# Quaternion memory laid out by component, with paired additions and a later fold of the last lane

## The edit

Keys, values, products and sums are held as four planes, one for each component (partition x 4 x 128), where the component was the innermost index. A product is one multiplication of 2048 elements by two broadcast inputs and six additions or subtractions of 256 elements (two planes each), where it was four multiplications of 512 and twelve additions of 128. For the second product the key is conjugated in place first. VectorE's second products of lanes 0 and 1 wait for two sums, the third lane for all four; TensorE takes the sums in the order 0, 1, 3, 2 (before: 0, 3, 1, 2). The normalised lanes go to the key's buffer in the original order of features. The folds of the last lane (three chunks) come after the output products.

```diff
-        for j in both:
-            for a in range(4):
-                ins = eng.tensor_tensor(prod[j % 2][:, a, :, :], rep(q1[j][:, :, a], 2, 4), q2[j], ALU.mult)
-            n[j] = c.mark(ins)
-        for step in range(3):
-            for j in both:
-                c.wait(n[j])
-                for r in range(4):
-                    a = order[r][step + 1]
-                    first = prod[j % 2][:, order[r][0], :, r ^ order[r][0]] if step == 0 else out[j][:, :, r]
-                    ins = eng.tensor_tensor(out[j][:, :, r], first, prod[j % 2][:, a, :, r ^ a],
-                                            ALU.add if sign(a, r) > 0 else ALU.subtract)
+    for j in L:
+        n[j] = c.mark(eng.tensor_tensor(prod[j % 2], rep(q1[j], 2, 4), rep(q2[j], 1, 4), ALU.mult))
+    for a in range(1, 4):
+        for j in L:
+            c.wait(n[j])
+            for sign, op in ((1, ALU.add), (-1, ALU.subtract)):
+                r = [i for i in range(4) if SIGN[a][i] == sign]
+                total = planes(prod[j % 2][:, 0], *r) if a == 1 else planes(out[j], *r)
+                ins = eng.tensor_tensor(planes(out[j], *r), total, planes(prod[j % 2][:, a], r[0] ^ a, r[1] ^ a), op)
+def conjugate(eng, key):
+    return eng.tensor_scalar(key[:, 1:4, :], key[:, 1:4, :], -1.0, None, ALU.mult)
...
-        key = [k.tmp(f"key{j}", [P, NQ, 4]) for j in L]
+        key = [k.tmp(f"key{j}", [P, 4, NQ]) for j in L]
...
+        LATE = fold.GROUPS
...
-                for j in (0, last, *L[1:last]):
+                for j in (*L[0:2], last, *L[2:last]):
...
-                folds(fold.vo_from, fold.chunks)
-                pe.wait_ge(S["folded"], fold.chunks)
+                folds(fold.vo_from, fold.chunks - LATE)
+                pe.wait_ge(S["folded"], fold.chunks - LATE)
...
+                folds(fold.chunks - LATE, fold.chunks)
+                pe.wait_ge(S["folded"], fold.chunks)
                 tail.tensor(pe)
...
-                dve.tensor_tensor(key[j][:, :, :], key[j][:, :, :], rep(n2[j][:, :], 2, 4),
+                dve.tensor_tensor(key[j][:, :, :], key[j][:, :, :], rep(n2[j][:, :], 1, 4),
...
-                quaternion_product(dve, c, front, [val[j][:, :, :] for j in L], kq, prod, bound, False, done=S["bound"])
-                dve.wait_ge(S["memory"], len(L))
-                memory = [ps[j][:, 0, :].rearrange("p (q c) -> p q c", c=4) for j in L]
-                n = quaternion_product(dve, c, front, memory, kq, prod, bound, True)
+                quaternion_product(dve, c, front[0:2], values, kq, prod, bound, S["bound"])
+                dve.wait_ge(S["bound"], 2)
+                quaternion_product(dve, c, front[2:], values, kq, prod, bound, S["bound"])
+                dve.wait_ge(S["bound"], len(front))
+                for j in front:
+                    conjugate(dve, key[j]).then_inc(S["conjugated"], 1)
+                dve.wait_ge(S["conjugated"], len(front))
+                dve.wait_ge(S["memory"], 2)
+                quaternion_product(dve, c, front[0:2], memory, kq, prod, bound, S["retrieved_dve"])
+                dve.wait_ge(S["retrieved_dve"], 2)
+                dve.wait_ge(S["memory"], len(L))
+                quaternion_product(dve, c, front[2:], memory, kq, prod, bound, S["retrieved_dve"])
```

More of the change, by code:

```diff
@@ L1719 @@
 SIGN = [[1, 1, 1, 1], [-1, 1, -1, 1], [-1, 1, 1, -1], [-1, -1, 1, 1]]
[L1722 to L1728, removed]
-    for r in range(4):
-        terms = sorted(range(4), key=lambda a: -sign(a, r))
-        assert sign(terms[0], r) > 0
-        order[r] = terms
-    n = {}
[L1734 to L1739, removed]
-            else:
-                c.wait(n[L[first_lane - 1]])
-        for j in both:
-            for a in range(4):
-                ins = eng.tensor_tensor(prod[j % 2][:, a, :, :], rep(q1[j][:, :, a], 2, 4), q2[j], ALU.mult)
-            n[j] = c.mark(ins)
-        for step in range(3):
-            for j in both:
-                c.wait(n[j])
-                for r in range(4):
-                    a = order[r][step + 1]
-                    first = prod[j % 2][:, order[r][0], :, r ^ order[r][0]] if step == 0 else out[j][:, :, r]
-                    ins = eng.tensor_tensor(out[j][:, :, r], first, prod[j % 2][:, a, :, r ^ a],
-                                            ALU.add if sign(a, r) > 0 else ALU.subtract)
[L1754 to L1758, removed]
@@ new lines, in planes, with quaternion_product @@
+def planes(ap, a, b):
+    step = b - a
+    stop = b + 1 if step > 0 else (b - 1 if b > 0 else None)
+    return ap[:, a:stop:step, :]
+def quaternion_product(eng, c, L, q1, q2, prod, out, done):
+    n = {}
+    for j in L:
[7 more added lines that the diff above has]
+                ins = eng.tensor_tensor(planes(out[j], *r), total, planes(prod[j % 2][:, a], r[0] ^ a, r[1] ^ a), op)
+            if a < 3:
+                n[j] = c.mark(ins)
+            else:
+                ins.then_inc(done, 1)
@@ L1842, in l1_quaternion @@
     NQ = NT * D // 4
-    S = k.signals("kv_ps key_in val_in sq norm2 root normed folding folded zeros spaced bound bound_pool retrieved memory memory_in n n_ps nT y "
+    S = k.signals("conjugated conjugated_pool retrieved_dve kv_ps key_in val_in sq norm2 root normed folding folded zeros spaced bound bound_pool retrieved memory memory_in n n_ps nT y "
                   "step pool_step" + LN_SIGNALS + TAIL_SIGNALS)
@@ L1848, in l1_quaternion @@
         st = [k.tmp(f"stats{j}", [P, NT, 10]) for j in L]
-        key = [k.tmp(f"key{j}", [P, NQ, 4]) for j in L]
-        val = [k.tmp(f"val{j}", [P, NQ, 4]) for j in L]
-        sq = [k.tmp(f"sq{j}", [P, NQ, 4]) for j in L]
+        key = [k.tmp(f"key{j}", [P, 4, NQ]) for j in L]
+        val = [k.tmp(f"val{j}", [P, 4, NQ]) for j in L]
+        sq = [k.tmp(f"sq{j}", [P, 4, NQ]) for j in L]
         n2 = [k.tmp(f"n2{j}", [P, NQ]) for j in L]
@@ L1854, in l1_quaternion @@
         inv = [k.tmp(f"inv{j}", [P, NQ]) for j in L]
-        bound = [k.tmp(f"bound{j}", [P, NQ, 4]) for j in L]
-        room = lambda group, a: k.group[group][:, a * 4 * T:(a + 1) * 4 * T].rearrange("p (a q c) -> p a q c", a=4, c=4)
+        bound = [k.tmp(f"bound{j}", [P, 4, NQ]) for j in L]
+        room = lambda group, a: k.group[group][:, a * 4 * T:(a + 1) * 4 * T].rearrange("p (a c n) -> p a c n", a=4, c=4)
         prod = [room("L1wo", 0), room("L1wo", 1)]
         pool_prod = [room("L3", 0)] * 2
-        nT = [v[:, :, :].rearrange("p q c -> p (q c)") for v in sq]
-        yT = [v[:, :, :].rearrange("p q c -> p (q c)") for v in val]
+        nT = [v[:, :, :].rearrange("p c n -> p (c n)") for v in sq]
+        normed = [v[:, :, :].rearrange("p c n -> p (c n)") for v in key]
+        yT = [v[:, :, :].rearrange("p c n -> p (c n)") for v in val]
         half_bias = w["bo1_row"]
@@ L1866, in tiles, with in_order @@
         def tiles(ap):
-            return ap.rearrange("p (t q) c -> p t (q c)", t=NT)
+            return ap.rearrange("p c (t q) -> p t c q", t=NT)
+        def in_order(ap):
+            return ap.rearrange("p t (q c) -> p t c q", c=4)
+        LATE = fold.GROUPS
         fold_bank = lambda n: ps[n % len(L)][:, 1, :]
@@ L1899, in _ @@
                         pe.wait_ge(S["bound"], j + 1)
-                    b = tiles(bound[j][:, :, :])
-                    pe.matmul(ps[j][:, 0, :], w["tri"], b.rearrange("p t n -> p (t n)"), start=True, stop=False)
+                    pe.matmul(ps[j][:, 0, :], w["tri"], bound[j][:, :, :].rearrange("p c n -> p (c n)"), start=True, stop=False)
+                    b = bound[j][:, :, :].rearrange("p c (t q) -> p c t q", t=NT)
+                    sums = ps[j][:, 0, :].rearrange("p (c t q) -> p c t q", c=4, t=NT)
                     for t in range(NT - 1):
-                        ins = pe.matmul(ps[j][:, 0, (t + 1) * P:], w["ones"], rep(b[:, t, :], 1, NT - 1 - t),
+                        ins = pe.matmul(sums[:, :, t + 1:, :], w["ones"], rep(b[:, :, t, :], 2, NT - 1 - t),
                                         start=False, stop=(t == NT - 2))
@@ L1914, in _ @@
                         for t in range(NT):
-                            ins = pe.transpose(ps[i][:, 1, t * P:(t + 1) * P], tiles(bound[i][:, :, :])[:, t, :],
+                            ins = pe.transpose(ps[i][:, 1, t * P:(t + 1) * P],
+                                               normed[i][:, t * P:(t + 1) * P],
                                                w["ident"])
@@ L1937, in _, with keep @@
                 act.activation(fold.spaced_ctx, k.ctxT_all[:, :, :], ACT.Copy).then_inc(S["spaced"], 1)
[L1938 to L1945, removed]
+                def keep(a, b):
+                    for n in range(a, b):
+                        act.wait_ge(S["folding"], n + 1)
+                        fold.keep(act, n, fold_bank(n)).then_inc(S["folded"], 1)
+                keep(0, fold.vo_from)
+                act.wait_ge(S["memory"], 3)
```

(36 more changed lines are left out.)

## What the kernel has to compute

```python
def quat_mul(q1, q2):
    r = r1 * r2 - i1 * i2 - j1 * j2 - k1 * k2
    i = r1 * i2 + i1 * r2 + j1 * k2 - k1 * j2
    j = r1 * j2 - i1 * k2 + j1 * r2 + k1 * i2
    k = r1 * k2 + i1 * j2 - j1 * i2 + k1 * r2

key, value = x @ Wk.T + bk, x @ Wv.T + bv      # features 4q..4q+3 are one quaternion
key = key / norm(key)                          # of each quaternion
memory = cumulative sum over positions of quat_mul(value, key)
retrieved = quat_mul(memory, conjugate(key))
x = layernorm(x + layernorm(retrieved / position) @ Wo.T + bo)
```

## Where the time went without the edit

| | before |
|---|---|
| median of 3 runs | 911.49 us (911.1 to 929.35) |
| the profiled execution: its own time | 910.84 us |
| its span (slowest core) | 909.0 us |
| VectorE busy | 531.3 us (58%) |
| TensorE busy | 677.6 us (75%) |
| GpSimd busy | 289.7 us (32%) |

### Profiler output for the unedited kernel

The page is one execution under the profiler, slowest core; times in us unless marked ns, Lnnn a source line. Parts: engine busy times, 40 slices in busy tenths (PEclk is TensorE's granted clock), DMA queues, the critical chain, the costliest instruction groups (busy, mean ns, idle before and its releaser), DMA issues. The chain is left out here.

```text
span 909.0 us, 11134 instructions; the slowest of 8 cores (902.1 to 909.0 us)
## 1 busy us (share of the span) xinstructions
PE 677.6 (75%) x3732; PEld 484.4 (53%) x3732; DVE 531.3 (58%) x1541; ACT 319.8 (35%) x734; POOL 289.7 (32%) x329
## 2 busy tenths in 40 slices
PE   4689997697769769997499554275797697589772
PEld 2565543585647745553379544253576465347541
DVE  1866542455698978874551379736544566482444
ACT  2344444342331238775023230032542122225332
POOL 2950100211276125553090149415000335300130
PEclk9878998698869879999599765585899599599685
DMA  8203000000000033000000040003200020100000
GB/s 225 80 1 81 13 1 0 2 1 0 1 0 1 1 110 133 1 1 1 0 1 1 24 163 0 0 1 114 24 1 1 19 61 30 30 1 2 1 0 7
DMA packets 14141, 25.74 MB, mean 28 GB/s; under 512 B 2964, under 2 KB 11060, under 8 KB 13060
## 3 DMA queue, kind: packets, MB, share of 16 engines
q1 hardware_dynamic: 13348, 23.50, 9.3%
q0 software_dynamic: 736, 1.53, 0.5%
HBM read 20.23 MB, written 2.68 MB: 25 GB/s over the span
## 5 line engine op out<-in xcount | busy, mean ns | idle before, releaser
L299 POOL TENSOR_TENSOR stats<-stats,minus_half 128x4 f32<-128x4 f32 (+2 forms) x45 | 43.4, 981 | 298.4 <-DVE stats L273 193.5
L2238 POOL TENSOR_TENSOR prob<-prob,inv 128x385 f32<-128x385 f32 (+1 forms) x48 | 41.9, 873 | 45.2 <-DVE inv L2218 45.1
L1201 DVE TENSOR_REDUCE nmax<-psum 128x4 f32<-128x308 f32 x64 | 28.7, 474 | 27.5 <-PE psum L1027 25.6
L2111 PE MATMUL psum<-QK,XT 128*128 128x385 f32 (+1 forms) x96 | 42.4, 532 | 1.8 <-POOL prob L2232 1.4
L2135 PE MATMUL psum<-pT,in_L2w 128*128 128x512 f32 (+1 forms) x80 | 40.4, 593 | 0.0
L1653 PE MATMUL psum<-h_parts,signs 128*128 128x512 f32 x160 | 39.8, 402 | 0.7 <-ACT XT L439 0.7
L1161 ACT ACTIVATE in_L2w<-psum 128x512 f32<-128x512 f32 (+1 forms) x48 | 28.0, 595 | 32.1 <-PE psum L1059 31.6
L2210 DVE TENSOR_REDUCE nmax<-psum 128x5 f32<-128x385 f32 (+1 forms) x48 | 27.8, 579 | 16.8 <-PE psum L2111 16.8
L1695 DVE SCALAR_TENSOR_TENSOR h_parts<-psum,h_parts 128x512 fp32r<-128x512 f32 x32 | 21.1, 686 | 24.2 <-ACT h_parts L1676 24.2
L1653 PEld LDWEIGHTS psum<-h_parts,signs 128*128 128x128 f32 x160 | 30.4, 192 | 7.9 <-ACT XT L439 1.0
L2121 PEld LDWEIGHTS psum<-in_const,prob 128*128 128x128 f32 x160 | 19.8, 141 | 23.9 <-issue 16.0
(11 more groups left out here) (634 smaller groups left out, 1944.7 us busy)
## 6 DMA issues: line engine op xcount, KB each, us to landing
in_L2w<-in_L2w_dram SPq DMA_DIRECT2D x2, 2048.0 KB, 12.8
query_parts<-q_half SPq DMA_DIRECT2D x32, 64.0 KB, 2.0
in_L1wi<-in_L1wi_dram SPq DMA_DIRECT2D x1, 2048.0 KB, 10.0
in_L1wo<-in_L1wo_dram SPq DMA_DIRECT2D x1, 2048.0 KB, 15.8
in_L1wi<-b_rows SPq DMA_DIRECT2D x1, 2048.0 KB, 9.1
in_L<-in_L_dram SPq DMA_DIRECT2D x1, 1988.0 KB, 11.2
in_L<-in_L_dram SPq DMA_DIRECT2D x1, 1280.0 KB, 18.9
in_L<-in_L_dram SPq DMA_DIRECT2D x1, 1028.0 KB, 13.9
```

Source lines behind the costliest of these rows:

```text
L299: pool.tensor_tensor(st[j][0:n_rows, 0:tiles, 9], st[j][0:n_rows, 0:tiles, 8], k.half[0:n_rows, 0:tiles], ALU.pow).then_inc(S["ln_rs"], 1)
L1201: dve.tensor_reduce(nmax[j % 2][:, t, HG * g:HG * g + HG], bank(n % 2)[:, 0:SC].rearrange("p (h n) -> p h n", n=CTX), AX.X, ALU.max, negat ...
L2111: pe.matmul(scored(u), XT[j][:, t * P:(t + 1) * P], QK[:, FIRST[hg]:FIRST[hg + 1], j, :], start=True, stop=True).then_inc(S["scores"], 1)
L2238: pool.tensor_tensor(prob[u % R], prob[u % R], rep(inv[u % R], 2, CTX), ALU.mult).then_inc(S["norm"], 1)
```

## A guess before measuring

VectorE was taken to set the end from first product to layer normalisation: 28 + 5 + 4.5 + 1.3 = 39 us, 12.5 shorter, with 1 us charged for late folds. Forecast 900 us, likeliest between 894 and 906.

## Measured

Run time went down by 1.1%.

The changed kernel takes 901.26 us (median of 6 runs, 900.29 to 902.26) where the kernel before takes 911.27: a ratio of 0.9889, 95% interval 0.9876 to 0.9903, or 10 us. The prediction of 900 us, between 894 and 906, holds the time.

A forecast was written before the change was run, and what follows sets the result against it.

The forecast's parts named there:

- VectorE sets the end from the first product to the layer normalisation; the 51.8 us there become 39: Between first product and layer normalisation, VectorE sets the end, idling about 3 us of 51.8; the stretch becomes 12.5 us shorter.
- 28 + 5 + 4.5 + 1.3: Predicted stretch in us: VectorE's six products, extra in the first two multiplications, extra in the additions, conjugations; given as 39.
- A lane's product takes 4.7 us: One lane's product on VectorE: 2.2 us for the 2048-element multiplication plus six additions of 256 at 0.41, 4.7 in all.
- Elements hardly change; instructions do: Where the change acts, element counts hardly change but instruction counts do; an addition of 256 was interpolated at 0.41 us.
- VectorE pays double beside GpSimd: 5 us more in the first two multiplications, 4.5 more in the additions: While GpSimd works its own lane, VectorE's doubled price stays, adding 5 and 4.5 us, except for multiplications that read PSUM.
- The 2.52 us wait goes: VectorE's 2.52 us wait for the memory sums disappears, since lanes 0 and 1 start on their own sums.
- The conjugations add 1.3 us: Conjugating the keys for the second products adds 1.3 us to VectorE's stretch before the layer normalisation.
- Nine chunks of folds start some 8 us earlier and end ahead of the normalised lanes: TensorE's first nine fold chunks need 17 us, start some 8 us earlier and still end ahead of the normalised lanes.
- The three late folds overrun the wait for the final normalisation and cost 1 us: The last three fold chunks, 5.6 us, go into TensorE's 5.04 us wait for the final normalisation; 1 us is charged.
- The strongest way to a slower end, 920 us: GpSimd's long instructions double VectorE's price in all six products: stretch grows 6 us, folds 3, kernel 920; no separate chance given.

## Review

### Why the prediction was right, and where its steps missed

The kernel went from 911.3 to 901.3 us, where 900 was forecast.

The main cause of the measured outcome is that VectorE's quaternion products got cheaper, above all their additions, and merging them in pairs is enough for it. With only the merged multiplication, the paired additions and the conjugation put into the kernel before, old layout and all, it took 897.2 us against 911.18 on the same chip, and the stretch between the key normalisation and the layer normalisation fell from 56.6 to 44.6 us; in the changed kernel it is 44.8. One lane's product, with GpSimd idle, fell from 6.48 to 4.68 us, 1.6 of it in the additions. VectorE computes six such products, two for each of three lanes (a lane is one of the core's four sequences; GpSimd computes the fourth); at this gain each they would make 10.8 of the 11.8 us, an estimate, since some of them run beside GpSimd. The planes alone, with the additions not merged, brought most of it too: 47.5 us. Merging and planes are two cures for the same cost, and together they gain hardly more than merging alone.

Point by point:

- *VectorE sets the end from the first product to the layer normalisation; the 51.8 us there become 39.* Right: they became 37.3 (median of the cores). The forecast took 12.5 us off for it, where its own terms, 28 + 5 + 4.5 + 1.3 = 38.8, give 13.0. The whole stage went from 102.6 to 92.7 us.
- *A lane's product takes 4.7 us.* Right: 4.68, with 2.29 for the multiplication (2.2 was taken) and 0.39 for an addition of 256 elements (0.41). The 0.41 is partly luck: it was drawn between a multiplication of 512 elements and an addition of 128 at 0.31 us, whose price was high for its stride and not for being an instruction. The reason given, fewer instructions, is half of it. With contiguous planes and still twelve additions, an addition of 128 elements fell from 0.327 to 0.229 us; with the old layout and pairs, 256 elements took the same 0.39 as on planes. What is dear is taking one float out of every four; two out of every four cost nothing extra. The Trainium skill, SBUF — State Buffer, Door 1, has a rule for it: SBUF has 16-byte lines, which are four floats, and full bandwidth takes "≥2 hits per line to absorb SRAM access latency". By that rule, pairs within a quaternion run at full rate, and the traces agree: 0.39 us for 256 elements in either layout.
- *Elements hardly change; instructions do.* This step failed. Outside the products the layout was put at nothing. The key additions went from 0.69 to 1.08 us, the value additions from 0.68 to 1.05 and the sums of squares from 0.67 to 1.01, since they now read in steps: 3.2 us up to the key normalisation. With the old layout restored the key additions were back at 0.69. This term was missing from the sum.
- *VectorE pays double beside GpSimd: 5 us more in the first two multiplications, 4.5 more in the additions.* About right in total, wrong in place. GpSimd's one long multiplication (5.04 us) stretched one key normalisation to 5142 ns, so the four took 7.48 us instead of 4.70, and the two multiplications behind them 5.43, only 0.85 more than alone. These 2.8 us lie ahead of the first product, where the forecast had no term. The additions paid more than forecast: at 0.39 us each the twelve of the first two lanes would take 4.7 us; they took 6.0 in the first products and 10.0 in the second, 1.3 and 5.4 more. With GpSimd's multiplication cut in four, the longest key normalisation fell to 1779 ns and the stretch between the two normalisations stayed at 44.4 us. The Trainium skill, SBUF — State Buffer, Who interferes with whom, states that a VectorE instruction with two SBUF inputs contends with a GpSimd instruction that reads SBUF, and that one with at most one SBUF input does not. The traces agree: multiplications with one input in PSUM took 2.25 us each beside GpSimd and 2.29 without it.
- *The 2.52 us wait goes.* It went, and was worth nothing. With the wait for all four sums put back, VectorE idled 5.24 us and the stretch between the normalisations took 44.7 us, as in the changed kernel: the early additions run into GpSimd's multiplication, twelve in 10.0 us, where after the wait they take 6.4.
- *The conjugations add 1.3 us.* They took 0.90.
- *Nine chunks of folds start some 8 us earlier and end ahead of the normalised lanes.* They started only 2.5 us earlier, counted from the first key projection (53.8 us instead of 56.3), and did end in time: TensorE then idled 4.2 us before the first normalised lane. With all twelve put back ahead of it, that lane's transposes came 2 us later.
- *The three late folds overrun the wait for the final normalisation and cost 1 us.* Wrong sign. Right is that the final transposes begin later, 2.41 us behind the start of the final normalisation instead of 1.15. But a late start is no late end here: the transposes follow a normalisation that takes VectorE 4.18 us, and at a granted clock of 1.00 instead of 0.50 they catch up and end 0.7 us behind it instead of 1.2. With all folds ahead again the stage took 94.0 us instead of 92.7. Of these 1.3 us only 0.4 come from the final transposes and 0.9 from the output products ahead of them, which begin 2 us later with the folds ahead; and on the slowest core of the changed kernel, where the output products got a lower clock, the late folds brought 0.2.

So the sum was to be -12.5 + 1 = -11.5 us. Measured in the stage it was -14.5 from the first product to the layer normalisation and +2.8 in the key normalisation (-11.8 together, rounded), +3.2 ahead of that and -1.3 behind the layer normalisation, -9.9 in all. That the forecast came within 1.3 us of the kernel's time is in part luck: two costs that it left out, 6 us together, met gains of 4.3 us beyond it.

The strongest way to a slower end, 920 us, had GpSimd's long instructions doubling the price in all six products. They held VectorE up only where both ran at once, and cutting GpSimd's multiplications in four changed the stretch by 0.4 us at most. The 6 us by which that rival let VectorE's stretch grow do not come out of its prices either: 36 additions at 0.9 us, three multiplications at 4.9, three at 2.2 and 1.3 for the conjugations make 55.0 us, 3.2 more than 51.8.

### What to carry to other kernels

Before a layout is changed for the sake of narrow operations, see whether the narrow ones can be merged so that each takes two or more neighbouring floats: here that gave the whole gain with the layout untouched (897.2 us), while the new layout made the operations that fill and reduce it about 1.5 times as long. Before a wait is taken away, look at what the earlier start meets: 5.24 us of waiting cost nothing where the other engine used them to finish work that would have stood in the way. Independent work for TensorE in its idle time ahead of a burst lets the burst run at the higher clock (2.49 us instead of 4.19); but see what the burst waits for: where it follows another engine at that engine's pace, only its end behind the last input counts, here 0.7 us instead of 1.2. And when work is moved, look at the place that it leaves: most of the gain of the late folds was there, and it changed from core to core with the clock.

### What the runs showed of the hardware

- VectorE, 128 partitions of fp32, both inputs and the output in SBUF, GpSimd idle: 128 elements in steps of four floats 0.327 us, 128 contiguous 0.229, 256 contiguous 0.39, 256 as two of each four 0.39. One 2048-element multiplication of two broadcast inputs takes 2.29 us, in either layout.
- A VectorE multiplication with both inputs in SBUF, 0.68 us long by itself, lasted 5142 ns beside a GpSimd multiplication of 5.04 us, and at most 1779 ns when GpSimd's came as four. The stretch that holds both took 44.8 and 44.4 us (44.7 to 44.9 and 44.9 to 45.0 on cores with the same clock in the key projections).
- Sixteen TensorE transposes took 4.19 us after 5.04 us of idle time at a granted clock of 0.50, and ended within 2.49 us, 0.69 us behind 5.75 us of folds, at 1.00. Both times they followed a VectorE normalisation of 4.18 us, and their ends lay 1.16 and 0.72 us behind its end.
- Behind 4.2 us of idle time TensorE's granted clock over the next 6.5 us was 0.74 in seven cores and 0.57 in the eighth, of one execution; behind 0.69 us of idle time it was 1.00 in all eight.
